# Second attention: where GpSimd issues the gathers of the next batch

### What does this kernel compute?

```python
x = x + L0_attention(layernorm(x), ctx, masks)        # 16 heads of 16
x = x + L0_ffn(layernorm(x))                          # 64 experts, each token goes to 4
x = x + L1_attention(layernorm(x), ctx)               # 16 heads of 64, no mask
x = x + L1_ffn(layernorm(x))                          # 8 experts, top 1, plus a dense MLP

# end of L0_ffn: each token sums its four experts' rows, weighted
out = zeros.at[token_idx].add(y[expert_id, pos] * perm_probs[:, None])

# L1_attention
q, k, v = heads(xn @ w_q), heads(ctx @ w_k), heads(ctx @ w_v)
out = heads_back(softmax(q @ k.T * 64 ** -0.5) @ v) @ w_o
```

### What does the change do?

`gathers_at(u)` says which gathers of the next batch GpSimd issues ahead of the scaling of step u - 1. For batch 1 it gave two at each of u = 0 to 7. Now it gives blocks 0 to 8 at u = 0 and one block at each of u = 1 to 7. Ahead of the first scaling there are thus ten gathers in place of four, and ahead of each of the next six scalings one in place of two. The number of gathers, their contents, their order and the batches after are as before.

```diff
         def gathers_at(u):
 
-            if u < R // 2:
-                return 1, (2 * u, 2 * u + 1)
+            if u < 8:
+                return 1, range(9) if u == 0 else (u + 8,)
             b, k = divmod(u + R - 4, PER_BATCH)
             return (b + 1, (k,)) if 1 <= b < B - 1 and k < R else (0, ())
```

### What did one profiled run look like?

The page is one execution under the profiler, slowest core; times in us unless marked ns, Lnnn a source line. Parts: engine busy times, 40 slices in busy tenths (PEclk is TensorE's granted clock), DMA queues, the critical chain, the costliest instruction groups (busy, mean ns, idle before and its releaser), DMA issues. The chain is left out here.

```text
span 1460.9 us, 23046 instructions
## 1 busy us (share of the span) xinstructions
PE 1382.2 (95%) x7248; PEld 913.2 (63%) x7248; DVE 776.8 (53%) x2162; ACT 657.4 (45%) x1443; POOL 549.6 (38%) x719
## 2 busy tenths in 40 slices
PE   7779999999996999998799999999999999999997
PEld 4447666667765777776444444444444677667886
DVE  7557777767821333332567677677656387521111
ACT  3446666663332232322466666666666212332221
POOL 0167878750772000004455636634434101222111
PEclk9979999999997999999999999999999999999999
DMA  8776455513764988997622212210010352112450
GB/s 255 230 222 198 163 184 176 166 34 113 262 243 167 282 279 282 283 286 263 229 78 82 66 58 68 78 58 30 30 59 1 54 179 73 40 46 76 149 167 25
DMA packets 176501, 209.31 MB, mean 143 GB/s; under 512 B 25285, under 2 KB 149993, under 8 KB 176400
## 3 DMA queue, kind: packets, MB, share of 16 engines
q1 hardware_dynamic: 141328, 153.93, 33.2%
q10 hardware_dynamic: 26624, 33.56, 6.3%
q0 software_dynamic: 8448, 20.55, 4.2%
HBM read 125.57 MB, written 84.97 MB: 144 GB/s over the span
## 5 line engine op out<-in xcount | busy, mean ns | idle before, releaser
L1224 POOL TENSOR_SCALAR a_prob<-a_prob,a_recip 128x512 f32<-128x512 f32 x256 | 174.9, 695 | 210.5 <-DVE a_recip L1357 210.0
L1425 ACT ACTIVATE a_prob<-a_ps_s,a_nmax 128x512 f32<-128x512 f32 x256 | 174.2, 686 | 89.5 <-DVE a_nmax L1352 79.6
L565 ACT ACTIVATE a_pT<-a_ps_t 128x512 f32<-128x512 f32 x256 | 150.3, 601 | 103.3 <-PE a_ps_t L505 94.2
L485 POOL TENSOR_SCALAR a_low<-a_low,a_nmax 128x512 f32<-128x512 f32 x256 | 174.0, 701 | 58.6 <-DVE a_nmax L542 58.4
L1352 DVE TENSOR_REDUCE a_nmax<-a_ps_s 128x1 f32<-128x512 f32 x256 | 163.6, 680 | 49.1 <-PE a_ps_s L1270 49.0
L1279 PEld LDWEIGHTS a_ps_t<-c_ident,a_prob 128*128 128x128 f32 x1024 | 110.0, 141 | 103.8 <-issue 62.4
L505 PE MATMUL a_ps_t<-c_ident,a_low 128*128 128x128 f32 x1024 | 155.6, 275 | 1.1 <-POOL a_low L485 1.1
L505 PEld LDWEIGHTS a_ps_t<-c_ident,a_low 128*128 128x128 f32 x1024 | 129.5, 142 | 24.9 <-POOL a_low L485 3.0
L1279 PE MATMUL a_ps_t<-c_ident,a_prob 128*128 128x128 f32 x1024 | 140.9, 280 | 3.8 <-POOL a_prob L1224 3.4
L1061 DVE COPY e_xT<-e_ps_x 128x512 f32<-128x512 f32 x64 | 44.2, 691 | 178.9 <-PE e_ps_x L977 178.9
L1366 DVE COPY a_pT<-a_ps_t 128x512 f32<-128x512 f32 x128 | 88.3, 690 | 85.2 <-PE a_ps_t L1279 84.8
(11 more groups left out here) (282 smaller groups left out, 2137.0 us busy)
## 6 DMA issues: line engine op xcount, KB each, us to landing
scratch_xe<-a_blank SPq DMA_DIRECT2D x36, 512.0 KB, 4.9
e_w<-in_L_ffn_w SPq DMA_DIRECT2D x64, 256.0 KB, 2.8
e_rows<-scratch_xe SPq DMA_DIRECT2D x64, 256.0 KB, 4.0
scratch_y<-e_y ACTq DMA_DIRECT2D x64, 256.0 KB, 3.8
e_w<-in_L_ffn_w SPq DMA_DIRECT2D x64, 128.0 KB, 3.4
a_kT<-scratch_kT SPq DMA_DIRECT2D x16, 512.0 KB, 3.6
a_v<-scratch_v SPq DMA_DIRECT2D x16, 512.0 KB, 4.4
a_qs<-scratch_qp SPq DMA_DIRECT2D x96, 64.0 KB, 3.1
```

Source lines behind the costliest of these rows:

```text
L485: nc.gpsimd.tensor_scalar(low[u % LOW][:, :], low[u % LOW][:, :], -1.0, nmax[:, u:u + 1], ALU.mult, ALU.add).then_inc(s["shifted"], 1)
L565: nc.scalar.activation(pT[n % 2][h][:, :, t * P:(t + 1) * P], ps_t[w % TB][:, :].rearrange("p (k s) -> p k s", k=NT), ACT.Exp).then_inc(s[ ...
L1224: nc.gpsimd.tensor_scalar(prob[w % PROBS][:, h, :], prob[w % PROBS][:, h, :], recip[:, 2 * w + h:2 * w + h + 1], 1.0, ALU.mult, ALU.mult). ...
L1425: nc.scalar.activation(prob[u % PROBS][:, h, :], ps_s[u % 2][h][:, :], ACT.Exp, bias=nmax[:, 2 * u + h:2 * u + h + 1], accum_out=total[:, ...
```

### What were the times without the change?

| | us |
|---|---|
| median of three runs | 1460.96 (1460.43 to 1462.23) |
| profiled execution, its own time | 1462.63 |
| its span | 1460.9 |
| TensorE busy (share of the span) | 1382.2 (95%) |
| VectorE busy | 776.8 (53%) |
| ScalarE busy | 657.4 (45%) |
| GpSimd busy | 549.6 (38%) |
| the 256 scalings on GpSimd (L1224), busy | 174.9 |
| the 16 gathers of batch 0 (L1208), start of the first and last | 673.1, 692.3 |
| the 48 gathers of the later batches (L1217), start of the first and last | 701.4, 939.8 |

### What did the forecast say?

GpSimd was taken to pace the first four steps of the second attention, TensorE to bound it afterwards. 3.4 us from the earlier wait plus 1.2 us from the clock gave 4.6 us off: 1456.4 us, range 1454.6 to 1459.0 us.

### Did it help?

About level: a run takes 0.38% less time than it did.

| | before | after |
|---|---|---|
| median of 19 runs each, us | 1462.23 | 1456.63 |
| ratio | | 0.9962, 95% interval 0.9950 to 0.9973 |
| span of the profiled execution, us | 1460.9 | 1454.7 |

The kernel became faster by 5.6 us. By the interval it is 4.0 to 7.3 us.

A forecast was written before the change was run, and what follows sets the result against it.

The forecast's parts named there:

- Ten gathers fit into GpSimd's 11.24 us of idle time: Before the first scaling of the second attention: six more gathers need 7.6 us, about 3.6 us stay idle, scaling unmoved.
- A step of GpSimd: First four steps of the second attention: with one gather 2.6 us instead of 3.85, fourth pair at 725.2 instead of 728.92.
- Of these 3.7 us TensorE gets 3.4: TensorE's wait for the fourth step's scaling: moves earlier by nearly 3.7 us, counted as 3.4 us.
- The discount: At TensorE's fourth-step wait: 3.4 us counted of nearly 3.7, because TensorE's own work and the exponentials must also get there.
- The second fall of the clock: TensorE at 1.2 GHz behind its fourth-step wait, 732 to 734 us: without it about 1.7 us come back, 1.2 counted.
- The first fall, at 724 us: TensorE at 1.2 GHz behind its second-step wait, granted clock 0.50 at 724 to 726 us; no gain counted for it.
- the sum: Gain for the whole kernel: 3.4 us from the earlier wait plus 1.2 us from the clock, 4.6 us.
- Gathers in a row might back up behind the loads: Before 712 us: 2 us per gather instead of 1.26, first scaling 4 us late, about 1464 us; slower by over 0.2%: 0.04.

### Why was the prediction right?

The kernel got faster because GpSimd, which paces the first four steps of the second attention, now needs 2.59 us for each of them instead of 3.85 us: it issues one gather beside the pair of scalings and no longer two. TensorE's transposes of the fourth step start 724.56 - 700.08 = 24.48 us after the first gather instead of 729.68 - 701.39 = 28.29 us, 3.8 us earlier. The clock's fall behind TensorE's last wait for GpSimd is gone too, 1.7 us. Together these are the 5.5 us by which the first product with the values comes earlier, counted from the first gather (32.11 us instead of 37.61 us). This is from a second profiled run of the changed kernel; in its first one the clock also fell before the first scores, and the product came 3.8 us earlier. The times give 5.6 us (4.0 to 7.3). With ten gathers in front but still two ahead of each of the next three scalings, the kernel took 1462.40 us, ratio 1.0003 (0.9988 to 1.0019): more gathers in front give nothing as long as two stand between these scalings.

- *Ten gathers fit into GpSimd's 11.24 us of idle time, with 3.6 us left, so the first scaling doesn't move.* Right. The second trace of the changed kernel has 3.71 us left, and the first scaling stands 15.97 us after the first gather, as before. The first trace has it 1.7 us later, since the clock fell while the first queries were projected. GpSimd was not the cause there, as it idled 5.39 us before that scaling.
- *A step of GpSimd falls from 3.85 to 2.6 us, and the fourth pair starts 3.7 us earlier.* Right: the pair starts 7.77 us behind the first instead of 11.56 us.
- *Of these 3.7 us TensorE gets 3.4, since its own work and the exponentials have to follow.* Too small by 0.4 us: it got 3.8. The discount wasn't needed. TensorE was ready before GpSimd even so, and still waits 0.89 us for it at the fourth step.
- *The second fall of the clock costs 1.7 us, of which I count 1.2.* The mechanism was right and the term too small by 0.5 us. With TensorE's waits filled by transposes that nobody reads, and GpSimd left as it was, the granted clock stayed at 1.00, full speed (2.4 GHz), and the first product came 1.70 us earlier than before. The time of that kernel, 1460.47 us, ratio 0.9989 (0.9970 to 1.0008), is not clear of the noise, so this size rests on the trace. The page "TensorE: Matmul & The Clock Gate" of the Trainium skill, Part 1, has the array drop to half its clock when it has been idle. By that rule filling the waits keeps the clock up, and the trace agrees.
- *The first fall, at 724 us, is not in the sum.* Right, and shown: with ten gathers in front but two per step again that fall didn't happen, and the first product came 37.58 us after the first gather, against 37.61 us before. TensorE spent the time won on a longer wait for GpSimd.
- *Gathers in a row might back up behind the loads, the first scaling would come 4 us late, and the time would be about 1464 us.* Their issue on GpSimd didn't back up: they kept their 1.26 us (0.95 + 0.30 idle) while the DMA engines' mean busy share was 1.03 to 1.10 in that stretch. The page "Perfetto Trace Analysis" of the Trainium skill, section "DMA Instruction — SWDGE (GPSIMD)", says that the profiler ends such an instruction when the descriptors are written and not when the data has moved. The trace agrees: 0.95 us on GpSimd, and at least 2.7 us from issue to landing in the trace of before. The load shows in the landing alone: in that trace the four gathers issued beside the loads took 5.7 to 6.0 us to land, the twelve later ones 2.7 to 3.9 us. The price of 1464 us also left out what fewer gathers between the scalings give back. With all 16 in front the first scaling was 3.9 us late, and the kernel took 1459.24 us, still less than before (ratio 0.9976, 0.9960 to 0.9991).
- *1456.4 us, from 4.6 us off.* The median is 1456.63 us. The prediction started from the median of three runs, 1460.96 us. Over 19 runs the kernel before has 1462.23 us, so the gain is 5.6 us and not 4.6 us. The two terms above, too small by 0.4 and 0.5 us, are most of what was missing. That the time itself came out within 0.3 us is in part luck: the start was 1.3 us too low and the gain 1.0 us too small, and the two nearly cancel.

What stays open is small. The share of the clock and that of the pace are each read from single traces, and no kernel had the faster pace with the fall kept. The spans of the first two profiled runs differ by 6.2 us, and not all of that is the change: 4.1 us lie ahead of the first gather, where the programs are the same, 3.8 us between it and the first product, and 1.7 us are given back behind the product. The next section but one shows where such differences come from.

### What carries over to other kernels?

When an engine off the main path issues DMAs between pieces of work that the bound engine waits for, look at the first steps of a stage by themselves: there no finished work is in store, and each issue (1.26 us here) can go straight into the bound engine's wait. Move issues into idle time that the trace shows, and count only so many as it holds: ten of 1.26 us were free in the 15.97 us from the first gather to the first scaling, and with sixteen the first product with the values came 3.5 us later than with ten. What counts is how many stay between the waited-for instructions, not how many are moved. And a fall of the clock isn't always a cost: here one in front of a wait for another engine cost nothing, and one with no such wait behind it cost 1.7 us.

### What did the runs show of the hardware?

The clock falls at other places from run to run of the same program, or stays low for longer. From the first product with the values to the end of the span, where TensorE's program is the same in all kernels and doesn't wait for a gather, the six traces take 720.2 us (the changed kernel's second run, the one with filled waits, the one with 16 gathers in front), 721.9 us (before, and the one with two gathers per step again) or 723.6 us (the changed kernel's first run): steps of 1.7 us. In the last one a slow stretch lies at the start of the tail's dense MLP. Its row there, and that of the changed kernel's second run, both up to 1204 us:

```profile
1190.97 13.44 PE L1632 MATMUL tl_ps_h<-c_maskb,late_w 128*128 128x512 f32 x24
```

```profile
1191.56 12.69 PE L1632 MATMUL tl_ps_h<-c_maskb,late_w 128*128 128x512 f32 x29
```

The first run did 24 of these matmuls in 13.44 us, the second 29 in 12.69 us. The first run's windows from 1190 to 1198 us have a granted clock of 0.50 and 0.65. At the start of the first layer's experts the windows show, in the trace of before and then in that of the first run after:

```profile
456.00:460.00 4.00, 3.45 (x11) 2.40 (x9) 0.52 (x1) 0.39 (x1) 0.00 (x0) 0.50 0.07 25
460.00:464.00 4.00, 3.72 (x9) 2.93 (x10) 0.50 (x2) 0.00 (x0) 0.00 (x0) 0.50 0.00 0
```

```profile
456.00:460.00 4.00, 3.17 (x19) 2.60 (x18) 1.02 (x2) 0.55 (x2) 0.00 (x0) 0.98 0.00 0
460.00:464.00 4.00, 4.00 (x23) 3.24 (x20) 1.51 (x3) 1.19 (x3) 0.00 (x0) 1.00 0.40 131
```

In the stretch from 456 to 464 us, one trace runs at half speed (1.2 GHz) and the other at full speed (2.4 GHz), though the programs don't differ there. TensorE had idled 9.4 us (before) and 9.3 us (after) in front of the experts' first transposes, which start at 452.90 and 451.18 us. So two single spans can't show a change of 4 us: the 30 runs of the kernel before took 1456.19 to 1468.51 us. It takes many runs of each kernel, or a distance inside one stage, in more than one trace.
